# Down products of the last stage as three one-pass products, one unit later

### What is the reference?

```python
logits = jnp.einsum('nh,eh->ne', xt, router_w)
probs = jax.nn.softmax(logits, axis=-1)
scores, expert_idx = jax.lax.top_k(probs, TOP_K)
scores = scores / jnp.sum(scores, axis=-1, keepdims=True)
gate = jnp.zeros((N, E), dtype=xt.dtype).at[jnp.arange(N)[:, None], expert_idx].add(scores)
h = jnp.einsum('nh,ehd->end', xt, up_proj)
hidden = jax.nn.silu(h[..., :D]) * h[..., D:]
out_e = jnp.einsum('end,edh->enh', hidden, down_proj)
out = jnp.einsum('ne,enh->nh', gate, out_e)
...
x = x + jnp.tanh(g_ffn[1]) * _L1_ffn_ref(_layernorm(x, axis=-1), L1_ffn_router_w, L1_ffn_up_proj, L1_ffn_down_proj)
```

### What does the change do?

In stage D the hidden tile `hb` gets a copy rounded to fp32r on ScalarE (`hh`), and GpSimd writes the rest, `hb - hh`, as `hl`. The down weights are split in the same way by GpSimd ahead of the attention stage (`WDH`, `WDL`). The down product of a unit becomes three one-pass products, WDH with hh, WDL with hh and WDH with hl, and TensorE runs it behind the up products of three units on, where it was two. The last unit of all keeps the float32 product. `hb` has four buffers, in both mixture stages. A group's sum is copied and turned in unit 2 of the next group and added to `X` in unit 4, where it was units 1 and 2.

```diff
-        hb = sb("hb", [P, 2, GT])
+        hb = sb("hb", [P, 4, GT])
+        hh = sb("hh", [P, 2, GT], F32R)
+        hl = sb("hl", [P, 2, GT], F32R)
+        WDH = sb("WDH", [P, 8 * P], F32R)
+        WDL = sb("WDL", [P, 8 * P], F32R)
...
@@ gpsimd
+            def split_down(m, n):
+                part = slice(n * 2, n * 2 + 2)
+                own = slice(n * 256, n * 256 + 256)
+                nc.gpsimd.tensor_copy(WDH[:, own], m.wd[:, part, :].rearrange("p k c -> p (k c)")).then_inc(m.d_split, 1)
+                wait_apart(pool, m.d_split, 2 * n + 1)
+                nc.gpsimd.tensor_tensor(WDL[:, own], m.wd[:, part, :].rearrange("p k c -> p (k c)"),
+                                        WDH[:, own].bitcast(F32), ALU.subtract).then_inc(m.d_split, 1)
+            def hidden_lo(m, u):
+                wait_apart(pool, m.hi_done, u + 1)
+                nc.gpsimd.tensor_tensor(hl[:, u % 2, :], hb[:, u % 4, :], hh[:, u % 2, :].bitcast(F32),
+                                        ALU.subtract).then_inc(m.lo_done, 1)
...
             for n in range(NG):
                 split_up(n)
+            for n in range(4):
+                split_down(mD, n)
...
-            with pool.Fori(0, NG - 1) as g:
-                inv_std(3 * NG + g + 2)
+            inv_std(3 * NG + 2)
+            for u in range(NG * mD.units - 1):
+                if u % mD.units == mD.units - 2 and u < 2 * mD.units:
+                    inv_std(3 * NG + 3 + u // mD.units)
+                hidden_lo(mD, u)
@@ tensor
+            def m_down_split(m, g, k):
+                wait_apart(pe, m.lo_done, m.units * g + k + 1)
+                if k == 0:
+                    pe.wait_ge(m.y_cp, START + g - 1)
+                cols = slice(k * P, (k + 1) * P)
+                for n, (w, h) in enumerate(((WDH, hh), (WDL, hh), (WDH, hl))):
+                    i = mm(Ybank[:, bass.ds(slot(g), GT)], w[:, cols], h[:, k % 2, :], start=k + n == 0,
+                           stop=k == m.units - 1 and n == 2, skip_group_check=True)
+                i.then_inc(m.dn, 1)
+            def m_down_last(m, g):
+                k = m.units - 1
+                wait_apart(pe, m.h_done, START + m.units * g + k + 1)
+                mm(Ybank[:, bass.ds(slot(g), GT)], m.wd[:, k, :], hb[:, k % 4, :], start=False, stop=True,
+                   skip_group_check=True).then_inc(m.dn, 1)
...
-                    m_down(m, g, k)
+                    if m is mB:
+                        m_down(m, g, k)
+                    elif k:
+                        m_down(m, g, k - 1)
+                    elif used(g, 0):
+                        m_down(m, g - 1, m.units - 1)
...
-                    if k == 1 and used(g, 0):
+                    if k == (1 if m is mB else 2) and used(g, 0):
                         m_turn(m, g - 1, Eb)
...
+                if m is mD and nxt is None:
+                    m_down_last(m, g)
@@ scalar
+            def m_hidden_hi(m, g, k):
+                act.wait_ge(m.h_done, START + m.units * g + k + 1)
+                if used(g, k):
+                    act.wait_ge(m.dn, START + m.units * g + k - 1)
+                A(hh[:, k % 2, :], hb[:, k % 4, :], ACT.Copy).then_inc(m.hi_done, 1)
...
-                    if k == 1 and used(g, 0):
+                    if k == (1 if m is mB else 2) and used(g, 0):
                         m_y_copy(m, g - 1)
...
+                    if m is mD and k:
+                        m_hidden_hi(m, g, k - 1)
+                    elif m is mD and used(g, 0):
+                        m_hidden_hi(m, g - 1, m.units - 1)
@@ vector
-                if used(g, k):
-                    dve.wait_ge(m.dn, START + m.units * g + k - 1)
-                V.tensor_tensor(hb[:, k % 2, :], sg[:, k % 2, :], CR[:, k % RING, :], ALU.mult).then_inc(m.h_done, 1)
+                if k >= 4 or used(g, 0):
+                    if m is mB:
+                        dve.wait_ge(m.dn, START + m.units * g + k - 3)
+                    else:
+                        dve.wait_ge(m.lo_done, m.units * g + k - 3)
+                V.tensor_tensor(hb[:, k % 4, :], sg[:, k % 2, :], CR[:, k % RING, :], ALU.mult).then_inc(m.h_done, 1)
...
-                    if k == 2 and used(g, 0):
+                    if k == (2 if m is mB else 4) and used(g, 0):
                         m_update(m, g - 1, Eb)
```

More of the change, by code:

```diff
@@ L231, in flamingo @@
             m.h_done = sem(m.name + "_hidden")
+            m.hi_done, m.lo_done, m.d_split = sem(m.name + "_hid_hi"), sem(m.name + "_hid_lo"), sem(m.name + "_down_split")
         mB.wh, mB.wl, mB.wd, mB.vals, mB.rep, mB.keep = WBH, WBL, W2T, valsB, repB, keepB
@@ L557, in m_up @@
                 m_linear(m, g, k)
+            def m_down_split(m, g, k):
[12 more added lines that the diff above has]
+                   skip_group_check=True).then_inc(m.dn, 1)
             def m_down(m, g, k):
+                if m is mD:
+                    m_down_split(m, g, k)
+                    return
                 wait_apart(pe, m.h_done, START + m.units * g + k + 1)
@@ L563, in m_down @@
                     pe.wait_ge(m.y_cp, START + g - 1)
-                mm(Ybank[:, bass.ds(slot(g), GT)], m.wd[:, k, :], hb[:, k % 2, :], start=k == 0,
+                mm(Ybank[:, bass.ds(slot(g), GT)], m.wd[:, k, :], hb[:, k % 4, :], start=k == 0,
                    stop=k == m.units - 1, skip_group_check=True).then_inc(m.dn, 1)
@@ L797, in _ @@
             m = mD
+            pe.wait_ge(mD.d_split, 8)
             m_body(m, 0, (3 * NG + 2, m, 1))
```

### What did one profiled run look like?

How to read it: one execution, slowest core, us unless ns; L and a number is a source line. 1 busy time by engine, 2 the same in 40 slices (tenths; PEclk the granted TensorE clock), 3 DMA queues, 4 the chain that set the end, 5 groups by cost and what they waited for, 6 DMA issues and landing times.

```text
span 307.6 us, 5453 instructions
## 1 busy us (share of the span) xinstructions
PE 278.5 (91%) x1646; PEld 209.3 (68%) x1646; DVE 235.0 (76%) x660; ACT 130.8 (43%) x275; POOL 87.6 (28%) x162
## 2 busy tenths in 40 slices
PE   6799869988999979969989899899899999999994
PEld 5589547666656646637878788789767676676661
DVE  2887879947888998787977977887568869777572
ACT  1497623242234323276656556464622332422330
POOL 8376130100082041452555654751110100100000
PEclk9999979997999999999999999999999999999999
DMA  6900056163143243000000000000043051430640
GB/s 216 351 39 1 4 199 183 52 211 114 41 140 131 48 148 120 26 0 2 2 1 2 0 2 3 0 2 1 6 155 116 29 210 39 153 107 19 233 145 34
DMA packets 15066, 25.26 MB, mean 82 GB/s; under 512 B 2341, under 2 KB 4339, under 8 KB 14835
## 3 DMA queue, kind: packets, MB, share of 16 engines
q1 hardware_dynamic: 12968, 23.88, 23.8%
q10 hardware_dynamic: 2072, 1.07, 1.3%
HBM read 22.98 MB, written 1.25 MB: 79 GB/s over the span
## 4 chain that ended last, share of the span: by engine, by line
PE 67%; DVE 9%; DMA 8%; ACT 5%; issue 4%; POOL 4%; SPq 2%; POOLq 0%; DVEq 0%; ACTq 0%
PE S L542 24%; PE Ybank L564 15%; PE Ybank L713 9%; DMA CR<-comb_rows 4%; PE bank L699 4%; PE S L689 3%; ACT pt L976 2%; DMA comb_rows<-ct 2%; PE Tb L482 2%; DMA X<-in_x 2%; DVE cmx L1334 1%; SPq L307 1%; PE bank L580 1%; POOL KT L354 1%; DVE xn L1059 1%
## 5 line engine op out<-in xcount | busy, mean ns | idle before, releaser
L861 ACT ACTIVATE sg<-S 128x512 f32<-128x512 f32 x64 | 38.1, 597 | 75.4 <-PE S L542 67.2
L1205 DVE TENSOR_TENSOR hb<-sg,CR 128x512 f32<-128x512 f32 x64 | 44.6, 697 | 15.0 <-issue 5.9
L1198 DVE TENSOR_TENSOR sg<-sg,S 128x512 f32<-128x512 f32 x64 | 43.5, 680 | 3.4 <-PE S L542 2.1
L337 POOL TENSOR_TENSOR rstd<-ve,mhalf 128x4 f32<-128x4 f32 x11 | 11.1, 1011 | 111.5 <-DVE ve L1052 111.5
L713 PE MATMUL Ybank<-VX,pt 128*128 128x128 f32 (+1 forms) x320 | 39.7, 275 | 0.0
L542 PE MATMUL S<-xh,WBH 128*128 128x512 f32 x64 | 34.6, 540 | 5.1 <-DVE kk L1125 2.7
L713 PEld LDWEIGHTS Ybank<-VX,pt 128*128 128x128 f32 (+1 forms) x320 | 37.9, 192 | 0.4
L542 PE MATMUL S<-xh,UPH 128*128 128x512 f32 x64 | 36.1, 564 | 0.0
L564 PE MATMUL Ybank<-hb,downw 128*128 128x512 f32 x64 | 33.0, 599 | 0.4 <-DVE hb L1205 0.4
L564 PE MATMUL Ybank<-hb,W2T 128*128 128x512 f32 x64 | 33.1, 602 | 0.0
L1334 DVE TENSOR_REDUCE cmx<-S 128x8 f32<-128x616 f32 x32 | 25.4, 794 | 4.6 <-PE S L689 4.3
(11 more groups left out here) (164 smaller groups left out, 502.9 us busy)
## 6 DMA issues: line engine op xcount, KB each, us to landing
CR<-comb_rows SPq DMA_DIRECT2D x64, 128.0 KB, 3.1
CR<-comb_rows SPq DMA_DIRECT2D x32, 256.0 KB, 3.3
w13raw<-in_w SPq DMA_DIRECT2D x1, 1088.0 KB, 11.0
X<-in_x SPq DMA_DIRECT2D x4, 256.0 KB, 6.2
upraw<-in_up SPq DMA_DIRECT2D x4, 256.0 KB, 4.0
out_x<-X SPq DMA_DIRECT2D x4, 256.0 KB, 3.3
cT<-in_ctxT SPq DMA_DIRECT2D x2, 308.0 KB, 5.6
CN<-in_ctx SPq DMA_DIRECT2D x1, 616.0 KB
```

The lines of the kernel that those rows point to most:

```text
L861: A(sg[:, k % 2, :], Gb[k % 2][:], ACT.Silu).then_inc(m.s_done, 1)
L1198: V.tensor_tensor(sg[:, k % 2, :], sg[:, k % 2, :], Ub[k % 2][:], ALU.mult).then_inc(m.t2, 1)
L1205: V.tensor_tensor(hb[:, k % 2, :], sg[:, k % 2, :], CR[:, k % RING, :], ALU.mult).then_inc(m.h_done, 1)
```

### How long did it take before?

| what | value |
|---|---|
| time, median of 3 runs | 310.07 us (307.72 to 310.26) |
| profiled execution, its own time | 309.45 us |
| its span in the trace | 307.6 us |
| TensorE busy | 278.5 us (91%) |
| VectorE busy | 235.0 us (76%) |
| ScalarE busy | 130.8 us (43%) |
| GpSimd busy | 87.6 us (28%) |
| in 250 to 260 us, a stretch of 10 us in stage D: TensorE, VectorE, ScalarE, GpSimd busy | 10.00, 8.11, 2.63, 0.00 us |

### Did it help?

New time over old: 1.0243, so slower.

| | before | changed |
|---|---|---|
| time, median | 308.89 us (4 runs, 305.13 to 310.26) | 315.48 us (4 runs, 313.19 to 319.31) |
| ratio | | 1.0243, 95% interval 1.0188 to 1.0299 |

The kernel became slower by 2.4%.

The account below looks back on a forecast made before the run. The prediction took TensorE's own queue to bound the last stage. From 310.1 us it took off 5.2 us saved, added 0.9 us for the tail and 0.2 us for stalls: 306.0 us, range 303.8 to 309.4 us.

Parts of the forecast that it names:

- The saving in TensorE's queue: In the last stage, three one-pass products replace a float32 down product, saving about 0.17 us per unit, 5.2 us over 31 units.
- VectorE beside GpSimd: In the last stage, VectorE's two products take 0.69 us each, inside a 2.07 us unit, so steady units do not stall.
- The rival: GpSimd slows both VectorE products to 1.06 us, adding 5.9 us per group, ending near 316 us; chance 0.20 of over 1% slower.
- The end: After the last up product, one more down product and unit 6's copy and subtraction make the tail 0.9 us longer.
- Small stalls: Where the norm and router work crowd VectorE in the last stage, small stalls add 0.2 us.

### Why was the prediction wrong?

The forecast was 306.0 us, in a range of 303.8 to 309.4 us, from 310.1 us; the kernel took 315.48 us, against 308.89 us before, so it became slower and not faster. The main cause is that GpSimd's new subtraction, 1.39 us in each of 31 units, and VectorE's products, scalings and copies that work on SBUF alone shut one another out. The product that writes the hidden tile `hb` rose from 692 to 899 ns, the norm's scaling from 343 to 824 ns, and TensorE's waits for VectorE's first product, `sg`, grew from none to 5.2 us. With GpSimd's subtraction cut to 8 columns and GpSimd kept nearly as busy by a power on 4 columns, the kernel took 309.1 us and not 315.3 us: 6.2 of the 8.2 us that it had lost against the 307.1 us of that comparison. Even so it was not faster than the kernel before: what TensorE's queue saved went, as far as is known, to the other steps below and to a later start of the stage.

- **The saving in TensorE's queue.** Three one-pass products in place of a float32 product were to save 0.17 us per unit, 5.2 us in all. The mechanism was right: a unit fell from 2.25 to 2.10 us in the chain of waits where nothing else held it, 0.15 us, which over 31 units would be 4.7 us. The term was too large by 0.5 us, since the three products took 0.70 us and not 0.69 us, and the six before them 1.40 us and not 1.39 us.
- **VectorE beside GpSimd.** The forecast put VectorE's two products at 0.69 us each, well inside a unit of 2.07 us, and so "no stall in the steady units". This is the step that failed. It took the 0.69 us over from a stretch where GpSimd was idle, and set the engines side by side in its sum as if they did not touch. One unit's `hb` and subtraction need 0.69 + 1.30 us one after the other, 1.99 of 2.10 us, and in the first groups the norm and the router's copies still have to find room. Where those crowd, at the ends of the first two groups, TensorE stood: from one turn of a group's sum to the next it took 23.4 us where it had taken 19.8 us. In the last group, without norm and router, most units ran near 2.10 us, with single waits of 0.26 us until its end.
- **The rival.** The forecast had named a way to a slower kernel: GpSimd's stream slows VectorE, both products of a unit take 1.06 us, VectorE becomes the limit in three groups, and the time ends near 316 us. The mechanism was right, but the chance given to a kernel slower by over 1% was only 0.20, and that 316 us came so near is in part luck. Only one of the two products was slowed, `hb`, to a mean of 0.90 us; `sg`, with an input in PSUM, stayed at 0.68 us. VectorE was 95 and 89% busy in the first two groups but 80% in the third, which took 18.0 us from turn to turn where it had taken 18.5 us. And a large part came from the norm, whose four instructions took 3.06 us in place of 1.11 us. A row of the kernel before had shown one product at 1.06 us beside a subtraction; that row should have set the main sum.
- **The end.** It was put at 0.9 us longer, and is 1.6 us longer: 5.6 us in place of 4.0 us from the last up product to the last turn. The last but one hidden tile must pass ScalarE's queue and GpSimd, and TensorE waits 1.13 us for it. With the power in place of the large subtraction that wait was still 1.16 us, so it does not come from the exclusion.
- **Small stalls.** The 0.2 us for them was too small even without the exclusion: the new copy on ScalarE stood in front of the norm's copy, and TensorE waited 1.8 us for the router's input. In the kernel with the power, whose ratio to the kernel before was 1.0066 (1.0025 to 1.0108), the norm's copy put first took these waits away, and the ratio fell to 1.0004 (0.9976 to 1.0032).
- **Outside the traced span.** The forecast had no term for it, and the changed kernel's time exceeds its span by about 0.8 us more than before (medians of 2.6 and 1.8 us). The cause stays open.

The Trainium skill says on its page "SBUF — State Buffer", under "Who interferes with whom", that a VectorE instruction with two SBUF inputs contends with a GpSimd instruction that reads SBUF, that copies and tensor_scalar can contend too in their two-port modes, and that the later one blocks fully. The trace agrees beside GpSimd's subtractions of 512 columns: `hb`, with two inputs in SBUF, took up to 1.60 us, the norm's four scalings `xn` 3.06 us together, and the update `X<-bank,X`, which has one input in PSUM, 0.68 us as before.

### What carries over to other kernels?

Before work goes to an idle GpSimd, list what VectorE does beside it and split that list by operands. In this kernel products of two SBUF tiles, scalings and copies within SBUF had to be added to GpSimd's time, end to end; products with an input in PSUM ran beside it, and so did the router's reductions and searches. Here one product and one subtraction were 1.99 us of a 2.10 us unit, too full for the norm's work beside them. And when a copy is added to an engine's queue, see what stands behind it there: a copy that has to wait, put in front of one that is ready, holds that one up as well, which cost TensorE 1.8 us of waits here.

### What did the hardware show that I had not expected?

- A VectorE product that meets a running subtraction does not get slower by a factor: all 13 `hb` that began inside one, more than 0.1 us before its end, ended 0.54 to 0.55 us after it, two of them at 1.57 and 1.60 us. A copy of 128x8 took 0.76 us beside a subtraction, where it averages 0.16 us in the kernel without the large subtractions.
- Work in SBUF is not always held. Inside subtractions of the changed kernel four `MAX8` took 0.39 us together, each `MATCH_REPLACE8` 0.16 us and a reduction 0.15 us, as long as in the kernel without the large subtractions.
- How long GpSimd is busy is not what blocks. Its power on 128x4 takes 1.01 us, yet the `hb` of the changed kernel that began inside one (at 243.53 us) took 0.69 us, and with 31 such powers in stage D in place of the large subtractions the mean of `hb` was 692 ns, with 0.69 to 0.71 us for the five that began inside a power. The Trainium skill's page "SBUF — State Buffer", in the same section, has the blocking last for the whole instruction; this operation, with 4 columns to read, did not show it, and the measurement decides.
